# Summing the planes of a 16-entry table decode in PSUM with identity matmuls, in a linear-attention and FFN kernel

### Which function is being tuned?

```python
def prb(x):                      # x: 2 x 4096 x 2048
    xn = layernorm(x)
    Q = relu(xn @ Wq.T + bq) * decay;  K = relu(xn @ Wk.T + bk) * decay
    V = xn @ Wv.T + bv                                    # 16 heads of 128
    KV = einsum('bhnd,bhne->bhde', K, V);  Ksum = K.sum(axis=2)
    Z = 1 / (einsum('bhnd,bhd->bhn', Q, Ksum) + 1e-6)
    attn = (einsum('bhnd,bhde->bhne', Q, KV) * Z) @ Wo.T + bo
    w = lambda idx: lut[idx]                              # lut: 16 values
    h = silu(xn @ w(gate_idx).T) * (xn @ w(up_idx).T)
    return x + attn + h @ w(down_idx).T
```

### Which lines change?

For the 79 tiles of B1, B2, B3 and B5a, VectorE makes all 16 planes and hands each to TensorE, which adds them up in four PSUM banks (128x2048 fp32) by multiplying with the identity matrix; VectorE then copies the sum to `wt` as bf16. Two plane buffers go back and forth over two new semaphores. The tiles are spread anew: A 38 to 30, B1 8 to 10, B2 12 to 22, B3 14 to 22, B5a 18 to 25, B4 39 to 20. In the last stage the weight slices rotate over three buffers instead of two. A tile of B4 waits once for the last identity matmul.

```diff
@@ g_vec
             vector.wait_ge(s_gc, vi + 1)
+            if ASSIST_LIST and k > ASSIST_LIST[-1]:
+                vector.wait_ge(s_pm, 16 * len(ASSIST_LIST))
...
-        GA = list(range(0, 38))
-        GB1 = list(range(38, 46))
-        GB2 = list(range(46, 58))
-        GB3 = list(range(58, 72))
-        GB5a = list(range(72, 90))
-        GB4 = list(range(90, NITER))
-        GB5b = []
+        GA = list(range(0, 30))
+        GB1 = list(range(30, 40))
+        GB2 = list(range(40, 62))
+        GB3 = list(range(62, 84))
+        GB5a = list(range(84, 109))
+        GB4 = list(range(109, NITER))
...
+        ASSIST_LIST = GB1 + GB2 + GB3 + GB5a
+        AORD = {k: a for a, k in enumerate(ASSIST_LIST)}
+        PS_ACC = [None]
+
+        def g_vec_a(vector, k):
+            a = AORD[k]
+            gb = gbs[k % 2]
+            vector.wait_ge(s_gc, VEC_IDX[k] + 1)
+            for v in range(16):
+                p = a * 16 + v
+                if p >= 2:
+                    vector.wait_ge(s_pm, p - 1)
+                i = vector.tensor_scalar(planes[v % 2][:], gb[:], float(v),
+                                         lutb[:, v : v + 1], ALU.is_equal, ALU.mult)
+                inc(i, "s_pl", s_pl, 1)
+            vector.wait_ge(s_pm, (a + 1) * 16)
+            if k > 1:
+                vector.wait_ge(s_go, 16 * (k - 1))
+            i = vector.tensor_copy(wts[k % 2][:], PS_ACC[0][:])
+            inc(i, "s_gv", s_gv, 1)
+
+        def g_pe(tensor, k):
+            a = AORD[k]
+            ps_acc = PS_ACC[0]
+            for v in range(16):
+                tensor.wait_ge(s_pl, a * 16 + v + 1)
+                if v == 0:
+                    tensor.wait_ge(s_gv, k)
+                for j4 in range(4):
+                    i = tensor.matmul(ps_acc[:, j4 * 512 : (j4 + 1) * 512], eye_sb[:],
+                                      planes[v % 2][:, j4 * 512 : (j4 + 1) * 512],
+                                      start=(v == 0), stop=(v == 15), skip_group_check=True)
+                inc(i, "s_pm", s_pm, 1)
...
@@ B1, TensorE (B2, B3 and B5a alike: behind the stage's own matmuls of a pass)
+                    for k in g_slice(GB1, t, OT):
+                        g_pe(tensor, k)
@@ B1, VectorE (B3 alike)
                     for k in g_slice(GB1, t, OT):
-                        g_vec(vector, k)
+                        g_vec_a(vector, k)
@@ B2, VectorE
+                        for k in g_slice(GB2, u, 32):
+                            g_vec_a(vector, k)
                         u += 1
-                        for k in g_slice(GB2, u - 1, 32):
-                            g_vec(vector, k)
@@ B5b
-        w3qb = [arena[:, i * 512 : (i + 1) * 512] for i in range(2)]
+        NW3 = 3
+        w3qb = [arena[:, i * 512 : (i + 1) * 512] for i in range(NW3)]
...
-                        if j >= 2:
-                            sync.wait_ge(s_mm, fB5(j - 2))
+                        if j >= NW3:
+                            sync.wait_ge(s_mm, fB5(j - NW3))
                         if j >= 1:
                             sync.wait_ge(s_xp[0], XB5 + 16 * j)
```

More of the change, by code:

```diff
@@ L111, in build @@
         s_ph = mk_sem(es0, "s_ph")
+        s_pl = mk_sem(es0, "s_pl")
+        s_pm = mk_sem(es0, "s_pm")
         def bwait(e):
@@ L518, in build @@
         ps_trb = esB1.enter_context(nc.psum_tensor("ps_trb", [128, 1024], BF16))
+        ps_acc1 = esB1.enter_context(nc.psum_tensor("ps_acc1", [128, 2048], F32))
+        PS_ACC[0] = ps_acc1
         VPT1, SPT1, TPT1 = 6, 3, 2
@@ L617, in build @@
         ps_q = [esB2.enter_context(nc.psum_tensor(f"ps_q{i}", [128, 512], F32)) for i in range(4)]
+        ps_acc2 = esB2.enter_context(nc.psum_tensor("ps_acc2", [128, 2048], F32))
         VB2, SB2, MB2 = C["s_ve"], C["s_sc"], C["s_mm"]
         XB2 = [C["s_x0"], C["s_x1"]]
+        PS_ACC[0] = ps_acc2
         with nc.Block() as blk:
@@ L695, in build @@
         ps_tr3 = esB3.enter_context(nc.psum_tensor("ps_tr3", [128, 1024], BF16))
+        ps_acc3 = esB3.enter_context(nc.psum_tensor("ps_acc3", [128, 2048], F32))
+        PS_ACC[0] = ps_acc3
         VB3, SB3, MB3 = C["s_ve"], C["s_sc"], C["s_mm"]
@@ L743, in _ @@
                         inc(i, "s_mm", s_mm, 1)
+                    for k in g_slice(GB3, t, OT):
+                        g_pe(tensor, k)
                 bdone(tensor)
@@ L806, in build @@
         ps_w = [esB5a.enter_context(nc.psum_tensor(f"ps_w{i}", [128, 1024], F32)) for i in range(2)]
+        ps_acc5 = esB5a.enter_context(nc.psum_tensor("ps_acc5", [128, 2048], F32))
+        PS_ACC[0] = ps_acc5
         VB5a, SB5a, MB5a = C["s_ve"], C["s_sc"], C["s_mm"]
@@ L868, in _ @@
                         inc(i, "s_mm", s_mm, 1)
+                        for k in g_slice(GB5a, u, 16):
+                            g_pe(tensor, k)
                         u += 1
@@ L1015, in _ @@
                         sync.wait_ge(s_go, 16 * (2 * IC + ic + 1))
-                        if j >= 2:
-                            sync.wait_ge(s_mm, fB5(j - 2))
+                        if j >= NW3:
+                            sync.wait_ge(s_mm, fB5(j - NW3))
                         if j >= 1:
                             sync.wait_ge(s_xp[0], XB5 + 16 * j)
-                        d = sync.dma_start(out=w3qb[j % 2],
+                        d = sync.dma_start(out=w3qb[j % NW3],
                                            in_=wh[2][ic, :, q * 512 : (q + 1) * 512])
@@ L1051, in _ @@
                                               hT_sl(ic, slice(t * 128, (t + 1) * 128)),
-                                              w3qb[j % 2], start=False, stop=(ic == IC - 1),
+                                              w3qb[j % NW3], start=False, stop=(ic == IC - 1),
                                               skip_group_check=True)
```

### What does the profiler show before the change?

The page is one execution under the profiler, slowest core; times in us unless marked ns, Lnnn a source line. Parts: engine busy times, 40 slices in busy tenths (PEclk is TensorE's granted clock), DMA queues, the critical chain, the costliest instruction groups (busy, mean ns, idle before and its releaser), DMA issues. The chain is left out here.

```text
span 5588.5 us, 35730 instructions; the slowest of 8 cores (5568.9 to 5588.5 us)
## 1 busy us (share of the span) xinstructions
PE 2516.8 (45%) x11649; PEld 1061.8 (19%) x11649; DVE 4253.3 (76%) x4539; ACT 523.5 (9%) x715; POOL 404.5 (7%) x428
## 2 busy tenths in 40 slices
PE   0578786967860004320000322244454546426666
PEld 0233332333320001100000101122221222202222
DVE  0788988888878818998998599979999999990000
ACT  4212121211210020000000000000000000000000
POOL 0000000000000000000000000100000000000000
PEclk9988898988985557655555656677777777768889
DMA  7111111111101130000001111011111111102222
GB/s 241 61 40 53 36 49 38 48 46 38 40 32 45 38 128 17 23 26 20 23 23 49 49 57 45 28 62 53 60 61 53 62 57 61 53 27 65 77 74 72
DMA packets 91124, 297.32 MB, mean 53 GB/s; under 512 B 11639, under 2 KB 33655, under 8 KB 79673
## 3 DMA queue, kind: packets, MB, share of 16 engines
q1 hardware_dynamic: 59484, 185.19, 10.0%
q0 software_dynamic: 31456, 109.86, 5.6%
HBM read 218.98 MB, written 76.02 MB: 53 GB/s over the span
## 5 line engine op out<-in xcount | busy, mean ns | idle before, releaser
L158 DVE TENSOR_TENSOR wt<-wt,plane 128x2048 bf16<-128x2048 bf16 x1935 | 2388.4, 1234 | 147.9 <-issue 4.8
L155 DVE TENSOR_SCALAR plane<-gb,lutb 128x2048 bf16<-128x2048 bf16 x1935 | 1454.9, 752 | 0.0
L470 PE MATMUL ps_rot<-wk_bf,xnT_sb 128*128 128x512 bf16 x2048 | 532.2, 419 | 43.6 <-ACT xnT_sb L434 43.6
L482 PE MATMUL ps_rot<-wv_bf,xnT_sb 128*128 128x512 bf16 x2048 | 464.2, 380 | 0.0
L1064 DVE TENSOR_TENSOR xo<-ps,xo 128x512 f32<-128x512 f32 x32 | 22.1, 692 | 522.4 <-PE ps L1050 452.3
L1050 PE MATMUL ps<-arena 128*128 128x512 bf16 x1376 | 329.9, 384 | 99.8 <-DMA arena<-w2h 99.8
L940 PE MATMUL ps_g<-arena,w1sb 128*128 128x512 bf16 x704 | 197.4, 444 | 387.5 <-DVE arena L973 291.2
L860 PE MATMUL ps_w<-arena 128*128 128x512 bf16 x512 | 140.5, 443 | 489.3 <-DVE arena L881 258.0
L940 PE MATMUL ps_g<-arena,KV_sb 128*128 128x512 bf16 x672 | 190.4, 448 | 287.1 <-DVE arena L973 287.1
L656 PE MATMUL ps_q<-arena 128*128 128x512 bf16 x512 | 138.3, 431 | 354.7 <-DVE arena L672 207.0
L470 PEld LDWEIGHTS ps_rot<-wk_bf,xnT_sb 128*128 128x128 bf16 x2048 | 206.3, 106 | 335.2 <-issue 163.2
(11 more groups left out here) (88 smaller groups left out, 1718.6 us busy)
## 6 DMA issues: line engine op xcount, KB each, us to landing
xt<-xb SPq DMA_DIRECT2D x32, 1024.0 KB, 5.2
gi<-g POOLq DMA_DIRECT2D x86, 256.0 KB, 3.9
w0h<-wt POOLq DMA_DIRECT2D x43, 512.0 KB, 3.0
w1h<-wt POOLq DMA_DIRECT2D x43, 512.0 KB, 3.0
w2h<-wt POOLq DMA_DIRECT2D x43, 512.0 KB, 3.0
arena<-w2h SPq DMA_DIRECT2D x172, 128.0 KB
xt<-wkT SPq DMA_DIRECT2D x16, 1024.0 KB, 6.2
xt<-wvT SPq DMA_DIRECT2D x16, 1024.0 KB, 5.9
```

The source lines that it names most:

```text
L155: vector.tensor_scalar(planes[v % 2][:], gb[:], float(v), lutb[:, v : v + 1], ALU.is_equal, ALU.mult)
L158: vector.tensor_tensor(wt[:], wt[:], planes[v % 2][:], ALU.add)
L470: tensor.matmul(ps_rot[j % 2][:], xnT_sb[:, dc * 128 : (dc + 1) * 128], wk_bf[:, dc, j * 512 : (j + 1) * 512], start=(dc == 0), stop=False)
L482: tensor.matmul(ps_rot[j % 2][:], xnT_sb[:, dc * 128 : (dc + 1) * 128], wv_bf[:, dc, j * 512 : (j + 1) * 512], start=(dc == 0), stop=False)
```

### How long did it take before?

| what | value |
|---|---|
| time, median of 2 runs | 5703.41 us (5696.15 to 5710.67) |
| the profiled execution's own time | 5590.06 us |
| its span | 5588.5 us |
| VectorE (DVE) busy | 4253.3 us, 76% |
| TensorE (PE) busy | 2516.8 us, 45% |
| ScalarE (ACT) / GpSimd (POOL) busy | 523.5 / 404.5 us |
| `arena<-w2h` transfers in the chain that ended last | 7% of the span |
| mean granted TensorE clock | 0.739 |

### What did the forecast say?

The prediction took VectorE to bound the kernel until the last stage. It summed -200 in A, +355 in the four assisted stages and -596 in B4 to about -440, and forecast 5270 us, range 5110 to 5560.

### What happened to the run time?

Faster: a run takes 10.7% less time than it did.

The kernel after takes 0.893 of the time before (95% interval 0.8913 to 0.8947), about 4988 against 5585 us, so some 597 us less.

What follows compares the result with a forecast made beforehand.

Steps and rivals of the forecast that it cites:

- -200: Stage A: eight of 38 tiles leave, 200 us less, where TensorE becomes the next limit.
- +355: Four assisted stages: 79 tiles at 22.5 us against 52 at 31.4, plus about 210 us of TensorE's own matmuls.
- -596: Stage B4, the one before the last: dropping from 39 tiles to 20 saves 596 us, still a little above TensorE's 677.
- the price of an assisted tile: Assisted stages: planes, eviction, filling and draining, and a cooler start make 22.5 us per tile.
- a plane at 1.1 us: Assisted tile: with two planes and semaphores both ways, 1.1 us per plane, 17.6 us per tile.
- the matmuls of these stages in line with the decode: Assisted stages: TensorE's own matmuls stand in line with the decode, about 210 us more.
- the third weight buffer brings nothing: Last stage: no gain, as transfers follow one another, with TensorE idle only 99.8 us for them.
- The feared case: Strongest rival, assisted tiles: cold identity matmuls, 1.7 us per plane, 31 us per tile, about 5930 us; slower had 0.07.
- 2.4 for the eviction: Assisted tile: VectorE's one eviction of 128x2048, twice the 1.2 us of the 128x1024 cast, 2.4 us.
- 1.5 for filling and draining: Assisted tile: 1.5 us for filling and draining.
- a cooler start: Assisted tile: 1 us more because the start is cooler.

### Why was the prediction right in its direction and too cautious in its size?

**What made the kernel faster.** VectorE was the limit in every stage but the last, and the change makes a decoded tile cheaper there: 31.4 us before, when VectorE made and added 16 planes; 21.1 us after, when TensorE adds them in PSUM. With the tiles spread as before, this alone gave a ratio of 0.931, in its shortest runs 5194 us where the kernel before takes about 5585. The new spread alone, with all additions on VectorE, was 1.5 to 1.7% slower (one core's span went from 5572 to 5656 us). Together they give 0.893, about 4988 us: beside the old spread with the sum in PSUM, stages A and B4 are 181 and 595 us shorter, and the 27 tiles cost the four assisted stages 570 us, 21.1 each, in place of the 879 us that they cost there with VectorE adding. That nets 206 us, which is 5194 - 4988.

**Where the time itself came out short.** The forecast was 5270 us, the kernel took about 4988. Of these 282 us, 118 lie in the start: the forecast subtracted from 5703 us, and the kernel before takes about 5585. The other 164 lie in the change, forecast at some 433 us and measured at 597, and these are the prediction's own error.

**The sum by stages.** The spans of one core, before and in the same kernel with two weight buffers in the last stage (4989.5 us in its shortest run; the full change took 4982 to 4997), with the forecast beside them:

| stages | before | after | difference | forecast |
|---|---|---|---|---|
| A | 1485 | 1304 | -181 | -200 |
| B1, B2, B3, B5a | 2055 | 2251 | +196 | +355 |
| B4 | 1342 | 748 | -594 | -596 |
| B5b | 543 | 542 | -1 | 0 |
| sum | 5425 | 4845 | -580 | -441 |

The step that failed is the +355 for the four assisted stages: they grew by 196 us. Of the 159 us between, 111 are the price of an assisted tile, put at 22.5 us where it is 21.1, above all by a plane at 1.1 us where it is 1.02; the other 48 are the matmuls of these stages in line with the decode, put at 210 us where they cost 162. A and B4 together came out within 21 us of their forecast. B4 was worked out, 19 tiles of 31.4 us; the 200 us of A were a guess below the 8 x 31.4 = 251 us that its tiles cost VectorE, and 181 came back.

**What held.** That VectorE bounds the stages, that fewer tiles in A and B4 pay until TensorE is the next limit (busy 1148 of 1304 and 632 of 748 us), and that the third weight buffer brings nothing that the kernel's time shows: with it and without it the shortest runs took 4982 to 4997 and 4989.5 to 4995 us. The feared case, identity matmuls cold throughout at 1.7 us per plane and a time of about 5930 us, did not come.

**What was mis-sized: the assisted tile.** The prediction took 22.5 us: 17.6 for the planes, 2.4 for the eviction, 1.5 for filling and draining and 1 for a cooler start. From eviction to eviction a tile that follows another takes 21.1 us, and two kernels with the sum in PSUM whose four stages differ by 27 tiles differ there by 2251 - 1681 = 570 us, again 21.1 each. The planes are the term that was too large: two start every 2.03 us, 1.02 each and not 1.1, which makes about 16.2 us. The eviction takes 2.2 us to the next plane and the draining about 0.9. The cooler start was too small, not too large: the first four planes of a tile take 5.8 us where two steady pairs take 4.06, so it costs 1.7 us. That the forecast for the whole tile missed by only 1.4 us is in part luck, as these errors offset each other. The overestimate is 79 x 1.4 = 111 us of the 159 us by which these stages came out shorter than forecast.

**The second mis-sized term: what the stages' own work costs.** Without the tiles the four stages took 2055 - 52 x 31.4 = 422 us before and take 2251 - 79 x 21.1 = 584 us after, 162 more where 210 were forecast. In the kernel with the old spread, 52 assisted tiles and 1681 us in these stages, it is 1681 - 52 x 21.1 = 584 us as well, so this part does not grow with the number of tiles. Stage by stage on core 0, worked out in the same way, it is 7 us in B1, 66 in B2, 8 in B3 and 80 in B5a. Most of it is seen in VectorE's waits. In B5a the first tile once filled part of the time in which ScalarE converts the weights, and VectorE waited 62.1 us there. Now a tile needs TensorE, whose queue holds the stage's own matmuls first. These are the waits in B5a, and under them those in B2, of the kernel with two weight buffers on core 0 (who waits for whom: us in total, times, longest):

```profile
DVE plane L205 <- PE ps_acc L222: 236.2, 186, 89.2
...
PE ps_w L911 <- ACT arena L895: 129.0, 2, 88.4
...
DVE arena L717 <- PE ps_q L702: 186.4, 32, 124.5
```

TensorE waits twice for weights, 129 us in all, and VectorE with it, 67 us more than its 62.1 before. In B2 VectorE waits 186.4 us for the Q matmuls, against 129.1 before, 57 more. The other 38 us were not traced to a wait.

**The clock.** The prediction's strongest rival had every identity matmul cold, because each tile pauses TensorE at its eviction. A part of it came true. These are the granted clocks (the third number from the end) of one assisted tile on core 7 of after: the pause at the eviction, the first 8 matmuls, and the other 56.

```profile
2948.20:2951.50 3.30, 0.02 (x1) 0.00 (x0) 3.11 (x3) 0.00 (x0) 0.20 (x1) 1.00 0.00 0
2951.60:2955.00 3.40, 3.40 (x8) 0.99 (x8) 2.01 (x2) 0.00 (x0) 2.95 (x3) 0.53 0.56 188
2955.30:2969.20 13.90, 13.02 (x56) 4.48 (x56) 9.59 (x13) 0.00 (x0) 0.00 (x0) 1.00 0.01 5
```

After 3.38 us without a matmul the clock was at the lower level (1.2 GHz) for nearly all of 8 matmuls, 0.425 us each, and then at 2.4 GHz to the tile's end. The pause thus costs two cold planes of 1.7 us, not sixteen. A tile of B5a on the same core that follows the stage's own matmuls without a pause, and one that follows a tile, show the price (start us, us):

```profile
3113.32 16.14 PE L222 MATMUL ps_acc<-plane,eye_sb 128*128 128x512 bf16 x64
...
3132.84 3.49 PE L222 MATMUL ps_acc<-plane,eye_sb 128*128 128x512 bf16 x8 [3.38 <-DVE plane L205]
3136.49 14.09 PE L222 MATMUL ps_acc<-plane,eye_sb 128*128 128x512 bf16 x56 [0.16 <-DVE plane L205]
```

The 64 matmuls take 16.14 us without the pause and 17.74 us behind it, 1.6 us more. All 25 tiles of this core that follow another tile directly have such cold matmuls, and none of the 16 in B5a without a pause has. The Trainium skill, "TensorE: Matmul & The Clock Gate", section "Wait — 56ns, not 53.3ns?", gives 426.7 ns from start to start for cold matmuls of 512 columns and 215.7 ns for warm ones. The trace agrees: 0.425 us in these 8, and 1.73 / 8 = 0.216 us when three plane buffers kept TensorE fed (8 matmuls started at 2790.20 us, the next at 2791.93).

**What two plane buffers cost.** The prediction priced the handing over at 1.1 us per plane and did not ask what a third buffer would save. With two plane buffers VectorE writes a plane, TensorE works through it, and only then is the buffer free again, so each engine waits for the other in every pair of planes (VectorE 0.42 us, and TensorE starts a matmul every 0.25 us where 0.216 is its own pace). With a third plane buffer in three of the four stages, a plane fell from 1.02 to 0.863 us, the waits of 0.42 us went away, and the kernel took about 4829 us, 0.863 of the time before.

### What carries over to other kernels?

When an engine bounds several stages, price the unit of its work and ask which other engine can take a part: moving units between stages bound by the same engine gains nothing, and making the unit cheaper pays for each one. When two engines pass buffers back and forth, work out the round trip: if it is longer than the slower engine's own pace, one more buffer is worth trying before anything else. Work handed to a second engine joins its queue in order, so look for places where that engine waits for something else, such as weights, because the first engine now waits there too.

### What did the runs show of the hardware that was not expected?

A pause of 3.38 us was enough for TensorE to start at half clock again, though it had been fed at a granted clock of 1.00 just before; it came back after 8 matmuls (3.40 us). Where in the tile the cold matmuls fall is not fixed. In the kernel with three plane buffers this tile came after the same pause:

```profile
2851.42 2.31 PE L224 MATMUL ps_acc<-plane,eye_sb 128*128 128x512 bf16 x8 [3.38 <-DVE plane L207]
2853.52 1.91 PE L224 MATMUL ps_acc<-wt,eye_sb 128*128 128x512 bf16 x4
```

Its first 8 matmuls took 2.10 us, most of them warm (granted clock 0.82 in these 2.1 us), and only the next ones were cold, 1.71 us for 4 (granted clock 0.50).

A compare-multiply over 128x2048 is recorded with 0.75 us, yet VectorE began one every 0.66 us when it had free buffers. With three plane buffers one started every 0.863 us, four times TensorE's 0.216 us, so TensorE set the pace and VectorE could have gone about a quarter faster.
